# Loads of the scans' lines moved behind the second mix and onto ScalarE's queue; the first gates made ahead of two transforms

### What does this kernel compute?

```python
def reference(x, ...):                      # x: 16 x 32 x 256 x 256, f32
    x = x + L0_conv(gn(x))                  # spectral: 32 x 32 low modes mixed over channels
    x = x + wavelet_pyramid(gn(x))          # changes the top left corner (128 x 128) only
    x = x + L2_conv(gn(x))                  # spectral again, the "second mix"
    x = x + scans(gn(x))
    return x

def L_conv(x):
    Wt = einsum('or,rabi->oabi', proj, coeff)
    sub = einsum('bcij,ocij->boij', rfftn(x)[..., :32, :32], Wt)
    return irfftn(sub padded with zeros)

def scans(x):                               # four directions, gates = sigmoid(weights)
    # out[0] = x[0]; out[i] = relu(w[i-1] * out[i-1] + x[i]), along H up and down, along W left and right
    ctx = concatenate([lc, rc, uc, dc], axis=1)
    return relu(einsum('bkhw,ck->bchw', ctx, conv_w) + conv_b)
```

### What was edited?

Three things. No group is loaded before the second mix's mixes are done; then the SP queue loads groups 0 to 2. The other 13 are loaded in the scans by ScalarE's queue, at the end of step m: group m // 4 + 3, its line 0 where m % 4 is 0 and its line 1 where m % 4 is 1; the SP queue of the scans only stores, and it loads the few words of the statistics, which ScalarE's queue did before. In the scans TensorE makes the transform of tile 0, then the gates of the first steps, and then the transforms of tiles 1 and 2; before, all three transforms came first.

```diff
@@ class Lines
-    EARLY = 8
+    EARLY = 3
-    def load(self, sp, g):
-        self.pg.wait(sp, self.x_in[g % self.NX], 96 * (g // self.NX))
+    def load_line(self, eng, g, r):
         dst = self.x_group(g).rearrange("p (n h w) -> p h n w", n=XG, h=2)
         src = self.source[:, g * XG * F:(g + 1) * XG * F].rearrange("(h p) (n r w) -> h r p n w", h=2, n=XG, r=RF)
         left = self.corner[:, g * XG * RF:(g + 1) * XG * RF, :].rearrange("p (n r) w -> r p n w", r=RF)
+        here = slice(r * (P // 2), (r + 1) * (P // 2))
+        for to, of in ((dst[here, 0, :, 0:Q1], left[r]), (dst[here, 0, :, Q1:W], src[0, r, :, :, Q1:W]), (dst[here, 1], src[1, r])):
+            eng.dma_start(to, of).then_inc(self.x_in[g % self.NX], 16)
+
+    def load(self, eng, g):
+        self.pg.wait(eng, self.x_in[g % self.NX], 96 * (g // self.NX))
         for r in range(RF):
-            ...
+            self.load_line(eng, g, r)
@@ phase_mix, block.sync
-                    for g in (0, 1, 3, 5, 7):
-                        lines.load(sp, g)
                     sp.wait_ge(mix_done, MQ)
-                    for g in (2, 4, 6):
+                    for g in range(lines.EARLY):
                         lines.load(sp, g)
@@ phase_scans, block.sync
+                with nc.allow_non_contiguous_dma(reason="a few words per channel"):
+                    for half in range(2):
+                        for b in range(B):
+                            r0 = (half * B + b) * C
+                            sp.dma_start(sts[r0:r0 + C, :], stats[:, b, :]).then_inc(sts_in, 16)
                 for m in range(NT):
-                    g = m // XG + lines.NX
-                    if m % XG == 0 and lines.EARLY <= g < NT // XG:
-                        if g >= NT // XG - 2:
-                            sp.wait_ge(y_done, NT // 2)
-                        lines.load(sp, g)
@@ phase_scans, block.tensor
-                for n in range(LEAD):
-                    transform(n)
+                transform(0)
                 pe.wait_ge(gate_parts.fetched, 16 * (1 + GateParts.LOADS))
                 gates_h(0)
                 gates_h(1)
                 gates_v(0)
+                for n in range(1, LEAD):
+                    transform(n)
                 pe.wait_ge(wt_done, 2)
@@ phase_scans, block.scalar
-                with nc.allow_non_contiguous_dma(reason="a few words per channel"):
-                    ...
-                            act.dma_start(sts[r0:r0 + C, :], stats[:, b, :]).then_inc(sts_in, 16)
...
+                def load_lines(m):
+                    g, r = m // XG + lines.EARLY, m % XG
+                    if g < NT // XG and r < RF:
+                        if g >= NT // XG - 2:
+                            act.wait_ge(y_done, NT // 2)
+                        pg.wait(act, lines.x_in[g % lines.NX], 96 * (g // lines.NX))
+                        lines.load_line(act, g, r)
+
                 for m in range(STEPS):
                     clamp(m)
                     if m + LEAD < NT:
                         x_copy(m + LEAD)
                     if m > NT:
                         raise_mean(m - 1)
                     take(m)
+                    load_lines(m)
                 raise_mean(STEPS - 1)
```

More of the change, by code:

```diff
@@ L1822, in raise_mean @@
                     nc.scalar.activation(z[m % NZ], z[m % NZ], ACT.Identity, bias=sts[:, 0:1]).then_inc(raised, 1)
-                with nc.allow_non_contiguous_dma(reason="a few words per channel"):
-                    for half in range(2):
-                        for b in range(B):
-                            r0 = (half * B + b) * C
-                            act.dma_start(sts[r0:r0 + C, :], stats[:, b, :]).then_inc(sts_in, 16)
                 for n in range(LEAD):
```

### What does the profiler show before the change?

One profiled execution on the slowest core, in us unless ns is written; L12 is line 12 of the kernel. 1 busy time (PEld: TensorE's weight loads), 2 busy tenths in 40 slices (PEclk: granted clock), 3 DMA queues, 4 the chain that ended last, 5 costly groups with the idle time before them and its releaser, 6 DMA issues.

```text
span 679.9 us, 18682 instructions; the slowest of 8 cores (670.8 to 679.9 us)
## 1 busy us (share of the span) xinstructions
PE 571.3 (84%) x7394; PEld 293.3 (43%) x7394; DVE 558.5 (82%) x1081; ACT 418.1 (62%) x795; POOL 286.3 (42%) x409
## 2 busy tenths in 40 slices
PE   2799995868985468699999899999799898999994
PEld 0244542654442347355544454554343333333432
DVE  2789983865885526499999899999899999999993
ACT  0666752633763416265555465565499898999896
POOL 0000001000001000045454454445499999999997
PEclk9899997878995767699999899999799999999999
DMA  8999932109932899023475866643255555555553
GB/s 243 271 278 289 341 127 83 66 33 284 322 89 62 189 204 200 4 78 93 112 186 147 187 171 155 182 111 94 74 185 175 171 186 173 183 175 187 180 180 124
DMA packets 97559, 112.08 MB, mean 165 GB/s; under 512 B 8896, under 2 KB 76352, under 8 KB 97344
## 3 DMA queue, kind: packets, MB, share of 16 engines
q1 hardware_dynamic: 97280, 110.89, 58.5%
q10 hardware_dynamic: 192, 0.00, 0.0%
HBM read 71.40 MB, written 38.54 MB: 162 GB/s over the span
## 4 chain that ended last, share of the span: by engine, by line
PE 24%; DVE 19%; ACT 7%; issue 4%; DMA 2%; POOL 1%; SPq 1%; DVEq 0%; POOLq 0%; ACTq 0%
PE ps L1747 13%; DVE s_ncx L1635 8%; DVE s_dx L1645 5%; PE ps L1733 4%; DVE low L1623 4%; ACT modes L1810 3%; PE ps L1739 3%; ACT s_cu L1796 2%; PE ps L1713 2%; PE ps L1721 2%; DVE tab L1645 2%; DMA s_part<-modes 1%; POOL modes L1687 1%; DMA out<-modes 1%; POOL s_u L1681 1%
## 5 line engine op out<-in xcount | busy, mean ns | idle before, releaser
L1681 POOL TENSOR_TENSOR s_u<-low,images 128x256 f32<-128x256 f32 x224 | 163.3, 729 | 96.0 <-DVE low L1623 91.0
L1635 DVE TENSOR_TENSOR_SCAN s_ncx<-ps,images 128x512 f32<-128x512 f32 x112 | 135.8, 1212 | 0.1
L1645 DVE TENSOR_TENSOR_SCAN s_dx<-ps,s_ncx 128x255 f32<-128x255 f32 x192 | 120.7, 668 | 0.1
L1623 DVE SCALAR_TENSOR_TENSOR low<-s_u,ps 128x256 f32<-128x256 f32 x253 | 99.6, 394 | 8.3 <-POOL s_u L1681 4.0
L1747 PE MATMUL ps<-s_cu,conv_w 64*64 64x256 f32 x1024 | 84.2, 399 | 19.9 <-ACT s_cu L1796 19.9
L1796 ACT ACTIVATE s_cu<-s_u 128x512 f32<-128x512 f32 x127 | 80.1, 630 | 30.1 <-POOL s_u L1681 28.1
L1687 POOL TENSOR_TENSOR modes<-modes,images 128x256 f32<-128x256 f32 x112 | 81.7, 730 | 7.0 <-ACT modes L1822 2.2
L1747 PE MATMUL ps<-s_ncx,conv_w 64*64 64x256 f32 x1024 | 79.4, 380 | 4.1 <-ACT modes L1806 4.1
L1806 ACT COPY modes<-ps 128x512 f32<-128x512 f32 x64 | 37.5, 586 | 49.7 <-PE ps L1747 40.1
L1810 ACT ACTIVATE modes<-ps,conv_b 64x256 f32<-64x256 f32 x128 | 60.0, 469 | 1.6
L1747 PE MATMUL ps<-s_dx,conv_w 64*64 64x256 f32 x768 | 59.8, 381 | 0.0
(11 more groups left out here) (239 smaller groups left out, 1008.9 us busy)
## 6 DMA issues: line engine op xcount, KB each, us to landing
images<-in_x SPq DMA_DIRECT2D x16, 1024.0 KB, 14.2
out<-modes SPq DMA_DIRECT2D x64, 256.0 KB, 2.1
images<-s_part SPq DMA_DIRECT2D x61, 256.0 KB, 2.8
images<-in_L_real SPq DMA_DIRECT2D x16, 512.0 KB, 11.8
images<-in_L_imag SPq DMA_DIRECT2D x16, 512.0 KB, 13.4
s_part<-modes SPq DMA_DIRECT2D x61, 128.0 KB, 2.0
s_part<-modes SPq DMA_DIRECT2D x122, 64.0 KB, 2.1
images<-in_x SPq DMA_DIRECT2D x28, 256.0 KB, 4.9
```

Source lines behind the costliest of these rows:

```text
L1623: op = nc.vector.scalar_tensor_tensor(carry[at % 2][:, :], prev, 0.0, g, ALU.max, ALU.mult)
L1635: nc.vector.tensor_tensor_scan(line(m, ncx[i][:].rearrange("p r w -> p (r w)")), line(m, pg.ps[:, H_GATES[m % 2]]), line(m, xs[tile_of(m)] ...
L1645: op = nc.vector.tensor_tensor_scan(line(m, dx[i][:, r, 1:W]), line(m, pg.ps[:, H_GATES[m % 2], r * W:(r + 1) * W][:, body]), line(m, ncx[ ...
L1681: op = nc.gpsimd.tensor_tensor(u[i][:, r, :], carry[at % 2][:, :], x, ALU.subtract)
```

### How fast was the old version?

| | |
|---|---|
| time, median of 3 (lowest, highest) | 680.53 us (679.41, 683.22) |
| the profiled execution | 681.81 us, span 679.9 us on core 2, cores 670.8 to 679.9 us |
| busy: PE, DVE, ACT, POOL | 84%, 82%, 62%, 42% of the span |
| second mix | 218 to 278 us |
| 235 to 250 us | PE busy 7.96 us, DVE 1.38, ACT 1.17; granted clock 0.66; DMA 208 GB/s |
| 310 to 330 us (scans) | PE busy 20.00 us, DVE 20.00, ACT 11.56, POOL 9.94; granted clock 1.00; DMA 93 GB/s |
| 350 to 400 us (scans with loads) | PE busy 47.68 us, DVE 47.79, ACT 26.41; granted clock 0.97; DMA 167 GB/s |

### What was predicted before the run?

Bounds: in the second mix TensorE, standing still while line loads fill the DMA engines; in the scans DVE and TensorE, both full. Terms: -11 + 6.5 - 3, about -8 us, giving 672.5 us, range 664 to 683.

### Did it help?

Change in run time: -0.44%.

The changed kernel takes 679.07 us (median of 20 runs, 676.02 to 690.36) against 681.01 us before (20 runs, 679.41 to 714.25). The ratio is 0.9956, 95% interval 0.9939 to 0.9973: 0.4% faster, 2 us by the medians and 3 us by the ratio, of the 8 us that were forecast. The time lies in the forecast range and moved the forecast way, by less than half of the forecast amount.

What follows compares the result with a forecast made beforehand.

Steps and rivals of the forecast that it cites:

- ScalarE's issuing: In the scans, line loads on ScalarE between a take and the next clamp cost 0.5 us a group over 13 groups, 6.5 us.
- The strongest way to the other side: In the scans, ScalarE's 2.0 us lands in full on the chain, 26 us for 26 lines: about 695 us; slower had 0.15.
- Stores on time: In the scans, the SP queue stores on time; of 8.0 us ScalarE waited for stores, 3 us reached the end: -3 us.
- The traffic makes TensorE's holes in the mixes: Second mix: TensorE stands still while loads fill the DMA engines; moving the groups gains 6.5 of 8.5 us.
- The V products: Second mix: with three groups landed by about 262 us, the 2.82 us hole in the V products goes, another 2 us.
- The start of the scans: DVE idles 5.81 us behind three transforms; with two moved behind the first gates it starts 2.5 us sooner.

### Why was the prediction too high a gain: ScalarE's issuing cost three times what was put down?

**The main cause.** The kernel became only 2 to 3 us faster (681.01 to 679.07 us as medians, ratio 0.9956 [0.9939, 0.9973]) because 13.7 us won ahead of the scans were nearly all given back in the scans' first half, which went from 185.9 to 197.0 us. The loss comes from ScalarE's own issuing of the lines: three DMAs in a row, 2.0 us, stand between a take (ScalarE's copy of a step's result) and the next clamp, in two steps of four, and each such step takes about 3.57 us instead of 2.86 us; the clamp begins 0.1 us after the third issue ends. With the very same 78 DMAs on the same queue, but spread over the four steps as 2, 1, 2, 1, the first half took 186.9 us; with all six in one step 225.7 and 230.4 us. The number of issues and the bytes are the same in the three, so neither sets the price; where the issues stand does.

**ScalarE's issuing: the step that failed.** The prediction saw the place, "TensorE's last product waits for the clamp", and put it at 0.5 us a group, 6.5 us in all, because ScalarE's sum of work (6.8 + 4.0 of 11.7 us) fits. Measured against 2.86 us a step, the 26 steps with a line to load are 19.0 us over (17.8 to 20.1 over the cores), about 1.5 us a group: three times that term. The steps without a load do not win it back: in them TensorE and DVE are both busy without a pause (5.50 of 5.50 us from 296.0 to 301.5 us). Busy time by the sum was the wrong measure. Take, issues, clamp, the last product and the next take follow one another in a ring, and 2.0 us of issuing lengthened it by 0.7 us, so about 1.3 us fitted in; that room is an estimate from these two numbers. The strongest way to the other side, as the prediction had it, charged 1 us beyond the slack for each of 26 lines; it was 0.7 us for each, so that mechanism was the nearer one.

**Stores on time: right, and also three times as large as put down.** The prediction refunded 3 us for stores that no longer queue behind loads on the SP queue. Over the first half the takes waited 9.6 to 18.5 us for stores before, by core, and at most 0.4 us after. The kernel before is 8.8 us over 2.86 us a step in its first 56 steps, nearly all of it in 7 or 8 long steps a core, and in most of these the take waits for a store; the changed kernel has none of them. So about 9 us and not 3 came back, which hid part of the first miss: 19.0 - 8.8 = 10.2 us lost in these steps, where 6.5 - 3 = 3.5 us were forecast. That these waits cost time was shown the other way round as well: with the 13 groups issued line by line by SP the takes waited 24.0 to 35.0 us for stores, and the first half took 192.7 us. That is still 4.3 us less than with three at a time on ScalarE. Moving the loads to ScalarE paid only with the spread, 186.9 us; one execution of that kernel, with all eight cores above a granted clock of 0.93, took 668.14 us.

**The traffic makes TensorE's holes in the mixes: right.** The prediction read pauses of TensorE without a releaser as an effect of the loads and counted 6.5 us for the mixes. They end 5.6 us sooner (245.0 to 239.4 us). The holes ahead of their matmuls went from 6.4 to 2.1 us in sum (median of the cores), 4.3 us of it; the rest is not divided here. With all eight early groups put behind the mixes in the kernel before, the mixes also ended at 239.8 us, and the holes in the V products, then under the loads, grew to 1.79 to 3.82 us. What the engine waits for in a hole was not measured by itself. But holes lie 256 instructions apart, and the page of the changed kernel lists a DMA queue of kind "instruction" with 58 packets and 0.95 MB. The Trainium skill ("Runtime: NRT & Kernel Launch", Instruction fetch mechanics) says that instructions come in blocks of 256 over a DMA queue of the sequencer's own and calls the cost of crossing a block mostly hidden. The spacing here agrees, and the cost does not: a hole in the mixes was 0.58 to 2.35 us with few loads under way and up to 3.77 us with many.

**The V products: right in size.** 2 us were forecast from the 2.82 us hole of one core. The V products went from 9.1 to 7.2 us in length, with the hole gone; on the other cores that hole was 0.53 to 1.90 us before, so not all of the gain was the hole.

**The start of the scans: the order of the transforms gave nothing that lasted.** 2.5 us were forecast for making the first gates ahead of two transforms. From the last V product to the first scan it is 7.4 us before and 3.8 us after, but with the old order put back in the changed kernel it is 5.1 us, so the order is worth 1.3 us there. By the first take nothing of it is left: 12.0 us from the last V product with the new order, 12.1 us with the old one, 14.4 us in the kernel before. That the forecast sum came near was luck. Where the other 2.3 us came from was not tested. The same eight matmuls of a transform take 1.11 us at a granted clock of 0.67 (core 2 before, 280 to 290 us) and 0.76 us at 0.87 (core 0 after, 260 to 270 us), so on that core the clock has a part; on four others it was 1.00 in that stretch before.

**What was not counted.** Between the mixes and the V products another 2.9 us were won (17.9 to 15.0 us) with no edit there. From 250 to 260 us before, the granted clock was 0.50 to 0.84 on seven cores and 1.00 on one; from 240 to 250 us after, it was 1.00 on six and 0.84 and 0.85 on two. That the clock made the 2.9 us is likely and was not tested. In all the part ahead of the scans won 13.7 us instead of 11, and 12.3 us of it were left at the first take.

The sum as it came out, on the cores' medians: -13.7 + 11.1 - 0.1 = -2.7 us, against -11 + 6.5 - 3 = -7.5, which the prediction rounded to about -8. The last `s_ncx` scan itself starts 1.9 us sooner (658.8 to 657.0 us, rounded); medians of stages do not add up exactly.

### What carries over to other kernels?

A DMA issued from a computing engine took time of that engine, here about 0.65 us each. Price it by the ring that it stands in and not by the engine's share of busy time: find the room in the ring (about 1.3 us on ScalarE in a step of 2.86 us, an estimate from this case) and put no more than that in one step. Pauses of TensorE that end in "issue" at equal distances in instructions shrank here when bulk loads moved away, so look for a later place for loads that nothing needs yet. But do not push many behind one another on the queue that must also carry a small store on which a stage's end waits: with eight groups there TensorE stood still for 17.96 us.

### What did the runs show of the hardware?

- TensorE's pauses in a stream of small matmuls lay 256 instructions apart. With few loads under way they were 0.58 to 2.35 us each (median 0.75), under about 200 GB/s of loads 0.30 to 3.77 us (median 2.17).
- Three DMA issues in a row held ScalarE 2.0 us between a take and the next clamp, six 3.9 us or more; a single one once took 1.54 us.
- A DMA issue to the stored parts took 0.33 us in an unhurried SP queue and 0.6 us in one that ran behind its work.
- At a granted clock of 0.81 TensorE got through 310 matmuls in 25 us where it did 374 at 1.00, and the scans' first half took 206.5 to 210.4 us on such cores and 183.8 to 188.6 us on the others of the same execution.
